# Plain attentions with the norm in the first of four slots, moments one batch further ahead, a bias row added on GpSimd, and the first experts ahead of the last turned batch

## The chip, the cores and the metric

The kernel runs on one core of a Trainium2 chip. The metric is the device time of one execution in microseconds (us), median of several runs. A profiled execution also gives its span, from the first to the last recorded instruction, and what each engine did when.

## The reference: what is computed

`x` is (8, 128, 128) in float32: eight batches of 128 tokens with 128 channels. It goes through four layers, each an attention over a context of the same shape and a feed-forward part, all with a residual. The plain attentions are those of layers 0, 1 and 3; layer 0 has no projections at all:

```python
def _L1_xattn_ref(q, k, v, wq_w, wq_b, wk_w, wk_b, wv_w, wv_b, proj_w, proj_b):
    # 16 heads of 8 channels
    qh = _split_heads(q @ wq_w.T + wq_b)
    kh = _split_heads(k @ wk_w.T + wk_b)
    vh = _split_heads(v @ wv_w.T + wv_b)
    scores = jnp.einsum('bhqd,bhkd->bhqk', qh, kh) / jnp.sqrt(jnp.float32(DEPTH))
    attn = jax.nn.softmax(scores, axis=-1)
    ctx = jnp.einsum('bhqk,bhkd->bhqd', attn, vh)
    return ctx @ proj_w.T + proj_b          # heads merged before

x = x + _L1_xattn_ref(_layernorm(x), ctx_1024, ctx_1024, ...)
x = x + _L1_ffn_ref(_layernorm(x), ...)
```

The feed-forward parts are a ternary gated one (bit0), a mixture of eight experts with gelu, top 2 and a capacity (moe1), an expert choice (ec2), and a second mixture (moe3). The attention of layer 2 keeps only the 32 largest scores of each query (topk attention).

## The kernel before

Each engine's instructions are written out by hand, in one stream for each engine. The streams meet through counting semaphores (`s["xn"]`, `s["sx"]`, ...) with constants from `of(phase, what, b)`; no scheduler changes an order. All of x stays in SBUF as `x_res`, and a phase (attn0, bit0, attn1, moe1, attn2, ec2, attn3, moe3) runs over the eight batches b = 0..7, B = 8, each of which is one tile of 128 tokens.

In a plain attention every engine has a function `step(b, p, has)`, called for b = 0 to 9 by `straight(step, LAG, LAG)`; `p` is the buffer b % 2, and `has(k)` says whether batch b + k exists. A step has four slots, g = 0 to 3, one for each group of four heads (NG = 4). At one time a step does parts of several batches: the norm and the query projection of b + 2, scores and softmax of b, products and output of b - 1 and b - 2. Per slot:

- TensorE (PE): `scores` of the next group (L853, one matmul of 512 columns), `turn_weights` (L944, four transposes of the softmax weights), `products` (L955). Once a step, in some slot: `turn_input` (L820, xn transposed), `project_queries` (L827, eight issues), `turn_back` (L975), `turn_output` (L983), `project_output` (L987).
- VectorE (DVE): the maximum (L2043) and its subtraction (L2051, which counts `sx`). Once a step: bn_stats and bn_aggr (L2062, L2075), the variance plus epsilon `ve` (L2083), `scaled` (L1881, xn from x_res, mean and rstd), the reciprocal of the sums and their use (L2072, L2078, tile `on`). The output is added in `add` for attn0 (L1910, x_res plus on, both in SBUF) and for attn1 and attn3 in two instructions, `add_bias_row` (L1904, the tile `t_row` from PSUM and `bo_row`) and the add of `t_row` to x_res (L2088).
- ScalarE (ACT): the exponential (L1537), copies out of PSUM: transposed weights (L1543), queries (L1496, four; L1493 in attn0), `copy_input` (L1485), products (L1549), onT (L1581).
- GpSimd (POOL): `scale_of` (L579, rstd from ve), `split` (L602 and L605, the queries written in two parts to `q_st` for `scores`), `bring_values` (L615).

A group's scores use the bank `S_BANK[g % 2]`, so scores of group g + 1 wait for `sx` of group g - 1:

```python
pe.wait_ge(s["sx"], of(ph, "sx", b, g + 1 - 2))
```

In attn1's last steps the routing of moe1 is woven in, by numbers of step and slot: `route_turn`, `route_logits`, `route_count` on TensorE, `route_pick` and `route_gates` on VectorE, and the values of attn2 (`values(2)`, eight adds of L1889, which also read PSUM). Then `experts_and_attention` follows: it runs moe1's experts, `inner` (L1074, into `H2_BANK`, gelu on ScalarE L1606) and `outer` (L1103), between the pieces of attn2.

## Time and profile before

| what | us |
|---|---|
| median of 3 runs | 762.78 (761.9 to 763.93) |
| the profiled execution | 761.86 |
| its span | 760.1 |
| busy in it: TensorE | 603.1 |
| VectorE | 590.9 |
| ScalarE | 507.3 |
| GpSimd | 289.7 |

No engine is busy all the time, since phases have different limits. In the trace attn0 runs from 23.4 to about 93, attn1 from 139.7 to 208.7, moe1 with attn2 to 483.5, attn3 from 569.3 to 637, and moe3 to the end. In moe1 with attn2, VectorE searches the 32 largest scores from 236.6 on; in moe3 TensorE is busy 120.7 of 123.0.

### The profile page before, as it was taken

To read this page: it belongs to the slowest core of one execution; us is meant where nothing else is said; L and a number is where in the kernel's file an instruction comes from. 1 tells how busy PE (TensorE), PEld (TensorE's weight loads), DVE (VectorE), ACT (ScalarE), POOL (GpSimd) and SP (SyncE) were. 2 spreads that over 40 slices of the span, in tenths; PEclk is the share of its full clock that TensorE was granted. 3 is DMA by queue.
4 is the path that set the end of the run, shared out by engine and by line. 5 is a ranking of instruction groups with operands and counts; after the bars stand their busy time and mean duration, and the time that the engine had idled before them with its cause. 6 is when DMAs were issued, how large, how long until landed. Compare 5 with 4: busy or idle time off the path is not lost. (4 is left out here: it accounts for less than half of the span.)

```text
span 760.1 us, 16002 instructions
## 1 busy us (share of the span) xinstructions
PE 603.1 (79%) x5147; PEld 491.1 (65%) x5150; DVE 590.9 (78%) x2639; ACT 507.3 (67%) x1102; POOL 289.7 (38%) x367
## 2 busy tenths in 40 slices
PE   6689877799798677777777653635987998999998
PEld 5466533566598566666666532434975667999998
DVE  8989899699716999999999999777458994333332
ACT  7467645588546788787878732111849887877785
POOL 6644111434025777777767674220024430000000
PEclk9689989799989999999999955556999999999999
DMA  4232455722300000000000110000060000000000
GB/s 139 36 47 10 111 182 135 186 42 35 55 2 1 2 1 2 1 2 2 1 1 2 48 55 11 0 0 1 2 223 1 1 2 1 5 5 8 6 5 8
DMA packets 37153, 26.19 MB, mean 34 GB/s; under 512 B 11286, under 2 KB 30798, under 8 KB 37071
## 3 DMA queue, kind: packets, MB, share of 16 engines
q1 hardware_dynamic: 37071, 25.18, 13.9%
q8 instruction: 42, 0.69, 0.4%
q14 instruction: 40, 0.33, 0.1%
HBM read 19.92 MB, written 3.67 MB: 31 GB/s over the span
## 5 line engine op out<-in xcount | busy, mean ns | idle before, releaser
L2188 DVE MATCH_REPLACE8 sb_shared<-sb_v,sb_shared 128x128 f32<-128x128 f32 x512 | 135.8, 279 | 0.0
L579 POOL TENSOR_TENSOR sb_rstd<-sb_ve,sb_minus_half 128x1 f32<-128x1 f32 x48 | 26.9, 562 | 264.4 <-DVE sb_ve L1876 202.1
L2182 DVE MAX8 sb_v<-sb_shared 128x8 f32<-128x128 f32 x512 | 110.8, 281 | 0.2 <-ACT sb_shared L1628 0.2
L1103 PE MATMUL bank<-sb_w,sb_hT 128*128 128x128 f32 x512 | 69.8, 279 | 33.2 <-ACT sb_id_rep L1637 33.2
L1733 ACT ACTIVATE sb_k_part<-bank,sb_b_col 128x128 f32<-128x128 f32 x256 | 70.8, 389 | 26.6 <-PE bank L1257 26.4
L1103 PEld LDWEIGHTS bank<-sb_w,sb_hT 128*128 128x128 f32 x512 | 63.1, 193 | 37.6 <-ACT sb_hT L1606 37.1
L2300 DVE SCALAR_TENSOR_TENSOR sb_x_res<-bank,sb_gates,sb_x_res 128x128 f32<-128x128 f32 x64 | 22.5, 351 | 72.1 <-PE bank L1265 72.1
L1074 PE MATMUL bank<-sb_ctx_tok,sb_w 128*128 128x128 f32 x512 | 70.6, 282 | 1.4 <-DVE sb_x_res L2088 1.4
L2051 DVE TENSOR_TENSOR sb_p_sb<-bank,sb_mx 128x512 f32<-128x512 f32 x96 | 65.8, 685 | 5.4 <-DVE sb_mx L2043 0.5
L1257 PE MATMUL bank<-sb_xnT,sb_w 128*128 128x128 f32 x512 | 68.9, 278 | 0.0
L2043 DVE TENSOR_REDUCE sb_mx<-bank 128x4 f32<-128x512 f32 x96 | 65.3, 680 | 3.6 <-PE bank L853 3.3
L1265 PE MATMUL bank<-sb_w,sb_k_part 128*128 128x128 f32 x512 | 67.1, 275 | 0.0
L1537 ACT ACTIVATE sb_p_sb<-sb_p_sb 128x512 f32<-128x512 f32 x96 | 61.6, 642 | 7.7 <-DVE sb_p_sb L2051 7.6
L1074 PEld LDWEIGHTS bank<-sb_ctx_tok,sb_w 128*128 128x128 f32 x512 | 63.9, 196 | 4.1 <-issue 4.1
L1543 ACT COPY sb_pt_sb<-bank 128x512 f32<-128x512 f32 x96 | 56.9, 593 | 14.0 <-PE bank L944 12.0
L853 PE MATMUL bank<-sb_k_st,sb_q_st 128*128 128x512 f32 x96 | 50.2, 523 | 16.3 <-DVE sb_p_sb L2051 12.3
L1257 PEld LDWEIGHTS bank<-sb_xnT,sb_w 128*128 128x128 f32 x512 | 62.2, 192 | 1.1
L1265 PEld LDWEIGHTS bank<-sb_w,sb_k_part 128*128 128x128 f32 x512 | 62.1, 192 | 0.0
L944 PE MATMUL bank<-sb_ident,sb_p_sb 128*128 128x128 f32 x384 | 61.5, 285 | 0.3 <-ACT sb_p_sb L1537 0.3
L944 PEld LDWEIGHTS bank<-sb_ident,sb_p_sb 128*128 128x128 f32 x384 | 49.7, 146 | 8.9 <-issue 2.8
L637 POOL TENSOR_TENSOR sb_x_res<-sb_x_res,sb_id_rep 128x128 f32<-128x128 f32 x64 | 29.2, 457 | 64.1 <-ACT sb_id_rep L1637 64.1
L646 POOL TENSOR_SCALAR sb_shared<-sb_shared 128x512 f32<-128x512 f32 x31 | 46.4, 1496 | 0.0
(335 smaller groups left out, 1396.5 us busy)
## 6 DMA issues: line engine op xcount, KB each, us to landing
sb_w<-in_L_ffn_w SPq DMA_DIRECT2D x16, 256.0 KB, 4.9
sb_k_st<-key_parts SPq DMA_DIRECT2D x64, 64.0 KB
sb_w<-in_L_ffn_W SPq DMA_DIRECT2D x16, 256.0 KB, 4.4
key_parts<-sb_k_part SPq DMA_DIRECT2D x6, 512.0 KB, 7.4
sb_k_part<-key_parts SPq DMA_DIRECT2D x4, 512.0 KB, 8.0
sb_k_st<-sb_k_part SPq DMA_DIRECT2D x48, 32.0 KB
sb_w<-in_L_ffn_W_down SPq DMA_DIRECT2D x2, 456.0 KB
sb_w<-in_L_ffn_W_up SPq DMA_DIRECT2D x1, 682.0 KB
```

The costliest lines, as they stand in the source:

```text
L944: ins = pe.transpose(PT_BANK[g % 2][:, P * j:P * (j + 1)], p_sb[:, g, j, :], ident[:, :])
L1074: ins = pe.matmul(H2_BANK[e % 2][:, P * c:P * (c + 1)], w1[:, e, P * c:P * (c + 1)], m_xnT[:, b, :], start=True, stop=True)
L1103: ins = pe.matmul(Y_BANK[1][:, 0:D], hT[:, e % 2, c, :], w2[:, e, c, :], start=(c == 0), stop=(c == NC - 1))
L1257: ins = pe.matmul(S_BANK[e % 4][:, P * c:P * (c + 1)], w1[:, e, P * c:P * (c + 1)], xnT[:, p, :], start=True, stop=True)
L1265: ins = pe.matmul(Y_BANK[e3 % 2][:, 0:D], hT3[:, e3 % 4, c, :], w2[:, e3, c, :], start=(c == 0), stop=(c == NC - 1))
L1537: act.activation(flat, flat, ACT.Exp, scale=C).then_inc(s["p"], 1)
L1543: act.copy(pt_sb[:, g % 2, :, :].rearrange("p j k -> p (j k)"), PT_BANK[g % 2][:, :]).then_inc(s["pt"], 1)
L1733: ins = act.activation(hT3[:, e % 4, c, :], S_BANK[e % 4][:, P * c:P * (c + 1)], ACT.Gelu, bias=b1_col[:, e, c:c + 1])
L2043: return own.mark(dve.tensor_reduce(mx[:, g, :], scores, AX, ALU.max))
L2051: dve.tensor_tensor(p_sb[:, g, :, :], scores, mx[:, g, :].unsqueeze(2).to_broadcast([P, GH, P]), ALU.subtract).then_inc(s["sx"], 1)
L2182: found[j] = own.mark(dve.max(v8[:, r, j, rnd, :], src[:, r, j, :]))
L2188: ins = dve.match_replace(sel[:, r, j, :], v8[:, r, j, rnd, :], src[:, r, j, :], TAKEN)
```

## The change

Four things change, all in the plain attentions and what borders on them.

1. VectorE: `scaled` of b + 2 stands at the head of slot 0 instead of in slot 2. The moments that it needs are made one batch further ahead (bn_stats and bn_aggr of b + 3 in slot 1, ve in slot 2), and those of batch 2 in what comes before the phase. In attn1 and attn3 the output is added by one instruction, `add`, in slot 3; the bias row has been added to x_res by GpSimd before.
2. TensorE: `turn_input(b + 2)` closes slot 0 (was: slot 2), and `project_queries(b + 2)` is in halves, groups 0 and 1 at the end of slot 1, 2 and 3 in slot 2 (was: all in slot 3). ScalarE's `copy_input` goes from the end of slot 1 to its head.
3. GpSimd: a step waits for xn of b + 2, adds the bias row to x_res of b + 2 (new), and splits b + 1; then come scale_of(b + 3) and bring_values(b + 1). Before, a step brought values, scaled, and split b + 2.
4. Between attn1 and moe1: `inner` of batch 0, experts 0 and 1, stands ahead of `turn_output` of batch 7, in two banks that are free there, and `values(2)` stands behind `route_gates`.

```diff
+        def inner_bank(b, e):
+            return (PT_BANK[0], O_BANK)[e] if (b, e) in ((0, 0), (0, 1)) else H2_BANK[e % 2]
...
+                    if has(2):
+                        pool.wait_ge(s["xn"], of(ph, "xn", b + 2))
+                        if layer is not None:
+                            output_bias(b + 2)
+                    if b >= 1 and has(1):
+                        split(ph, b + 1, 1 - p)
+                    if has(3):
+                        scale_of(ph, b + 3, 1 - p)
                     if has(1):
                         bring_values(ph, b + 1, 1 - p)
                     if layer is None and b == 0:
                         split_late(HB + 2)
                         split_late(HB + 3)
-                    if has(3):
-                        scale_of(ph, b + 3, 1 - p)
-                    if has(2):
-                        split(ph, b + 2, p)
+                def output_bias(b):
+                    pool.wait_ge(s["xn"], of(ph, "xn", b))
+                    pool.tensor_tensor(xb_of(b), xb_of(b), bo_row[:, layer, :], ALU.add)
...
+                scale_of(ph, LAG, 0)
                 if not scaled:
                     split(ph, 0, 0)
+                if layer is not None:
+                    pool.wait_ge(ld_small, SMALL)
+                    output_bias(0)
                 bring_values(ph, 0, 0)
                 if layer is not None:
-                    scale_of(ph, 2, 0)
+                    output_bias(1)
                 split(ph, 1, 1)
...
-            def project_queries(ph, b, p, to=A_BANK):
+            def project_queries(ph, b, p, to=A_BANK, groups=range(NG)):
                 layer = LAYER.get(ph)
                 pe.wait_ge(s["xnT"], of(ph, "xnT", b))
-                for g in range(NG):
+                for g in groups:
                     w = id_rep[:, g, :, :] if layer is None else wq_rep[:, layer, g, :, :]
                     ins = pe.matmul(to[:, P * g:P * (g + 1)], w.rearrange("p a f -> p (a f)"),
                                     xnT[:, p, :], start=True, stop=True)
-                ins.then_inc(s["q_ps"], 1)
+                if NG - 1 in groups:
+                    ins.then_inc(s["q_ps"], 1)
...
+            def inner(mo, b, e):
+                pe.wait_ge(s["hT"], of(mo, "hT", b, e + 1 - 2))
+                for c in range(NC):
+                    ins = pe.matmul(inner_bank(b, e)[:, P * c:P * (c + 1)], w1[:, e, P * c:P * (c + 1)],
+                                    m_xnT[:, b, :], start=True, stop=True)
+                ins.then_inc(s["h_ps"], 1)
...
-                        if g == 3 and has(2):
-                            project_queries(ph, b + 2, p)
+                        if g == 2 and has(2):
+                            project_queries(ph, b + 2, p, groups=(2, 3))
...
+                            if (b, g) == (B + 1, 1):
+                                pe.wait_ge(ld_moe1, 32 * E)
+                                inner("moe1", 0, 0)
+                                inner("moe1", 0, 1)
...
-                        if g == 2 and has(2):
+                        if g == 0 and has(2):
                             turn_input(ph, b + 2, p)
+                        if g == 1 and has(2):
+                            project_queries(ph, b + 2, p, groups=(0, 1))
...
+                        if (b, g) == (1 - LEAD, 2):
+                            pe.wait_ge(s["x"], of("attn1", "x", B - 1))
+                        if has(kp) and (bp, pair) != (0, 0):
+                            inner(mo, bp, 2 * pair)
...
                             copy_products(b - 1)
+                        if g == 1 and has(2):
+                            copy_input(ph, b + 2, p)
...
-                        if g == 1 and has(2):
-                            copy_input(ph, b + 2, p)
...
+                    q = 1 - p
                     for g in range(NG):
                         if has(0):
                             n = maximum(b, g)
                         if g == 0 and has(2):
+                            scaled(ph, b + 2, p).then_inc(s["xn"], 1)
+                        if g == 1 and has(3):
                             if before:
-                                hold(dve, s["x"], of(before, "x", b + 2))
-                            m = own.mark(dve.bn_stats(stats[:, p, :], xb_of(b + 2)))
-                        if g == 2 and has(2):
-                            scaled(ph, b + 2, p).then_inc(s["xn"], 1)
+                                hold(dve, s["x"], of(before, "x", b + 3))
+                            m = own.mark(dve.bn_stats(stats[:, q, :], xb_of(b + 3)))
                         if g == 3 and has(-2) and layer is not None:
-                            t = add_bias_row(ph, b - 2, p, R_BANK)
+                            add(ph, b - 2, p, R_BANK)
...
-                        if g == 0 and has(2):
+                        if g == 1 and has(3):
                             need_alone(m)
-                            m = own.mark(dve.bn_aggr(mv[:, p, :], stats[:, p, :]))
+                            m = own.mark(dve.bn_aggr(mv[:, q, :], stats[:, q, :]))
                         if g == 0 and has(-2):
                             need(r)
                             dve.tensor_tensor(on[:, p, :].rearrange("p (h d) -> p h d", h=NH), o[:, :, 0:DK],
                                               rden[:, p, :].unsqueeze(2).to_broadcast([P, NH, DK]), ALU.mult)\
                                .then_inc(s["on"], 1)
-                        if g == 0 and has(2):
+                        if g == 2 and has(3):
                             need(m)
-                            dve.tensor_scalar(ve[:, p, :], mv[:, p, 1:2], LN_EPS, None, ALU.add).then_inc(s["var"], 1)
+                            dve.tensor_scalar(ve[:, q, :], mv[:, q, 1:2], LN_EPS, None, ALU.add).then_inc(s["var"], 1)
                         if g == 0 and has(-2) and layer is None:
                             add(ph, b - 2, p, R_BANK)
-                        if g == 3 and has(-2) and layer is not None:
-                            need(t)
-                            dve.tensor_tensor(xb_of(b - 2), xb_of(b - 2), t_row[:, p, :], ALU.add).then_inc(s["x"], 1)
...
-                            if (b, g) == (B + 1, 1):
-                                dve.wait_ge(s["vc"], of(ph, "vc", B - 1))
-                                values(2, bank[0:2])
...
                     route_gates(0)
+                    dve.wait_ge(s["vc"], of(ph, "vc", B - 1))
+                    values(2, bank[0:2])
...
+                    if b == B:
+                        moments("attn1", LAG, 0, (s["x"], of(ph, "x", LAG)))
...
+                    if b == LAG:
+                        moments("attn3", LAG, 0, (s["x"], of(ph, "x", LAG)))
...
+            moments("attn0", LAG, 0)
```

Where rows stand now, on three engines. In what follows sb_ before a name means a tile in SBUF, bank a bank of PSUM; the new kernel's lines are numbered anew. VectorE in a steady step of attn1, before, from bn_aggr in slot 0 to the add of t_row in slot 3:

```order
L2075 BN_AGGR sb_mv<-sb_stats 128x2
L2078 TENSOR_TENSOR sb_on<-bank,sb_rden 128x128
L2083 TENSOR_SCALAR sb_ve<-sb_mv 128x1
L2043 TENSOR_REDUCE sb_mx<-bank 128x4
L2051 TENSOR_TENSOR sb_p_sb<-bank,sb_mx 128x512
L2043 TENSOR_REDUCE sb_mx<-bank 128x4
L1881 TENSOR_SCALAR sb_xn<-sb_x_res,sb_mv,sb_rstd 128x128
L2051 TENSOR_TENSOR sb_p_sb<-bank,sb_mx 128x512
L2043 TENSOR_REDUCE sb_mx<-bank 128x4
L1904 TENSOR_TENSOR sb_t_row<-bank,sb_bo_row 128x128
L2051 TENSOR_TENSOR sb_p_sb<-bank,sb_mx 128x512
L2088 TENSOR_TENSOR sb_x_res<-sb_x_res,sb_t_row 128x128
```

And after, from slot 1 to the head of the next step (L2061 is the maximum, L2069 its subtraction, L1903 `scaled`, L1931 the one add):

```order
L2061 TENSOR_REDUCE sb_mx<-bank 128x4
L2083 BN_STATS sb_stats<-sb_x_res 128x6
L2069 TENSOR_TENSOR sb_p_sb<-bank,sb_mx 128x512
L2094 BN_AGGR sb_mv<-sb_stats 128x2
L2061 TENSOR_REDUCE sb_mx<-bank 128x4
L2069 TENSOR_TENSOR sb_p_sb<-bank,sb_mx 128x512
L2102 TENSOR_SCALAR sb_ve<-sb_mv 128x1
L2061 TENSOR_REDUCE sb_mx<-bank 128x4
L1931 TENSOR_TENSOR sb_x_res<-bank,sb_x_res 128x128
L2069 TENSOR_TENSOR sb_p_sb<-bank,sb_mx 128x512
L2061 TENSOR_REDUCE sb_mx<-bank 128x4
L1903 TENSOR_SCALAR sb_xn<-sb_x_res,sb_mv,sb_rstd 128x128
```

`scaled` stands ahead of slot 0's subtraction, L1904 and L2088 have become L1931, and each of the three moments instructions stands one slot further.

TensorE at the end of attn1, before (L894 is route_logits, L902 and L905 route_count, L1074 inner, L1103 outer; wr and w are weights of the router and the experts, ctx_tok holds the turned norm of moe1):

```order
L894 MATMUL bank<-sb_wr,sb_ctx_tok 128x8 x4
L983 MATMUL bank<-sb_ident,sb_on 128x128
L902 MATMUL bank<-sb_r_mask_b,sb_before_b 128x32
L905 MATMUL bank<-sb_r_mask_b,sb_ones_b 128x24
L905 MATMUL bank<-sb_r_mask_b,sb_ones_b 128x16
L905 MATMUL bank<-sb_r_mask_b,sb_ones_b 128x8
L987 MATMUL bank<-sb_wkvo_T,sb_onT 128x128
L1074 MATMUL bank<-sb_ctx_tok,sb_w 128x128 x8
L1103 MATMUL bank<-sb_w,sb_hT 128x128 x4
```

And after (L919, L904 inner, L1008 turn_output, L927 and L930 route_count, L1012, L1126 outer):

```order
L919 MATMUL bank<-sb_wr,sb_ctx_tok 128x8 x4
L904 MATMUL bank<-sb_ctx_tok,sb_w 128x128 x8
L1008 MATMUL bank<-sb_ident,sb_on 128x128
L927 MATMUL bank<-sb_r_mask_b,sb_before_b 128x32
L930 MATMUL bank<-sb_r_mask_b,sb_ones_b 128x24
L930 MATMUL bank<-sb_r_mask_b,sb_ones_b 128x16
L930 MATMUL bank<-sb_r_mask_b,sb_ones_b 128x8
L1012 MATMUL bank<-sb_wkvo_T,sb_onT 128x128
L1126 MATMUL bank<-sb_w,sb_hT 128x128 x4
```

The eight matmuls of inner stand ahead of route_count and of both parts of batch 7's output; outer follows these directly.

GpSimd in a steady step of attn1, before:

```order
L579 TENSOR_TENSOR sb_rstd<-sb_ve,sb_minus_half 128x1
L602 TENSOR_TENSOR sb_q_st<-sb_qb,sb_one 128x512
L605 TENSOR_TENSOR sb_q_st<-sb_qb,sb_q_st 64x512
L615 COPY sb_v_cur<-sb_v_aug 128x16x9
```

And after, where L728 is the bias row, L605 and L608 split, L582 scale_of:

```order
L728 TENSOR_TENSOR sb_x_res<-sb_x_res,sb_bo_row 128x128
L605 TENSOR_TENSOR sb_q_st<-sb_qb,sb_one 128x512
L608 TENSOR_TENSOR sb_q_st<-sb_qb,sb_q_st 64x512
L582 TENSOR_TENSOR sb_rstd<-sb_ve,sb_minus_half 128x1
L618 COPY sb_v_cur<-sb_v_aug 128x16x9
```

The bias row stands first and needs xn of b + 2, the split of b + 1 follows it, and the row of rstd stands behind the split.

## Rows read from the trace of the kernel before

**Rows 1.** Windows: stretch, length, busy PE, PEld, DVE, ACT, POOL, PEclk, DMA share, GB/s.

```profile
67.07:74.13 7.06, 6.59 (x67) 4.61 (x67) 6.85 (x16) 5.49 (x12) 3.20 (x4) 1.00 0.37 7
139.72:154.18 14.46, 11.83 (x78) 8.19 (x78) 12.82 (x25) 9.29 (x20) 6.33 (x8) 0.70 0.77 187
154.18:183.07 28.89, 27.89 (x276) 19.91 (x276) 28.47 (x66) 24.90 (x62) 12.63 (x16) 1.00 0.21 39
569.29:592.96 23.67, 18.68 (x154) 13.16 (x153) 19.96 (x40) 20.77 (x46) 9.50 (x12) 0.93 0.00 1
592.96:600.56 7.60, 7.28 (x72) 5.17 (x72) 7.22 (x17) 6.60 (x17) 3.19 (x4) 1.00 0.01 2
600.56:614.99 14.43, 14.10 (x138) 9.92 (x138) 13.85 (x34) 12.38 (x31) 6.30 (x8) 1.00 0.01 2
```

**Rows 2.** Timeline of PE in a dense stretch of attn1: start, duration.

```profile
182.44 1.06 PE L827 MATMUL bank<-sb_xnT,sb_wq_rep 128*128 128x128 f32 x8
183.33 0.60 PE L975 MATMUL bank<-sb_ident,sb_oT_sb 128*128 128x128 f32 x4
183.86 0.42 PE L955 MATMUL bank<-sb_pt_sb,sb_v_cur 128*32 128x128 f32 x8
...
185.44 0.50 PE L853 MATMUL bank<-sb_k_st,sb_q_st 128*128 128x512 f32 x1
...
186.66 0.33 PE L983 MATMUL bank<-sb_ident,sb_on 128*128 128x128 f32 x1
186.75 0.47 PE L853 MATMUL bank<-sb_k_st,sb_q_st 128*128 128x512 f32 x1
...
187.94 0.49 PE L987 MATMUL bank<-sb_wkvo_T,sb_onT 128*128 128x128 f32 x2
188.35 0.47 PE L853 MATMUL bank<-sb_k_st,sb_q_st 128*128 128x512 f32 x1
```

**Rows 3.** Timeline of DVE in a steady batch of attn3: start, duration.

```profile
604.50 1.17 DVE L1881 TENSOR_SCALAR sb_xn<-sb_x_res,sb_mv,sb_rstd 128x128 f32<-128x128 f32 x1
```

**Rows 4.** All instructions of L1881 (`scaled`): duration ns min/median/max.

```profile
L1881 DVE TENSOR_SCALAR sb_xn<-sb_x_res,sb_mv,sb_rstd x48: 332/346/1221, 9.4 to 730.9; 128x128 f32<-128x128 f32 x48
```

**Rows 5.** Timeline of POOL in the same batch of attn3.

```profile
604.30 1.28 POOL L605 TENSOR_TENSOR sb_q_st<-sb_qb,sb_q_st 64x512 fp32r<-64x512 f32 x1
```

**Rows 6.** Timeline of POOL ahead of moe1's first add.

```profile
212.15 0.46 POOL L677 TENSOR_TENSOR sb_x_res<-sb_x_res,sb_bias_row 128x128 f32<-128x128 f32 x1
```

**Rows 7.** All instructions of L1910, the add of attn0: duration ns min/median/max.

```profile
L1910 DVE TENSOR_TENSOR sb_x_res<-sb_x_res,sb_on x8: 291/292/1029, 47.9 to 94.9; 128x128 f32<-128x128 f32 x8
```

**Rows 8.** Timeline of ACT in the same batch of attn3.

```profile
601.83 1.17 ACT L1496 ACTIVATE sb_qb<-bank,sb_bq_rep 128x128 f32<-128x128 f32 x4
```

**Rows 9.** Timeline of all engines in attn0, batch 6.

```profile
75.98 1.04 POOL L602 TENSOR_TENSOR sb_q_st<-sb_qb,sb_one 128x512 fp32r<-128x512 f32 x1 [3.32 <-ACT sb_qb L1493]
76.14 1.03 DVE L1910 TENSOR_TENSOR sb_x_res<-sb_x_res,sb_on 128x128 f32<-128x128 f32 x1
```

**Rows 10.** Waits of DVE, 93 to 209, then attn3: total, times, longest.

```profile
DVE sb_x_res L2274 <- PE bank L1202: 4.9, 1, 4.9
...
DVE sb_rden L2072 <- PE bank L975: 2.2, 3, 1.5
...
DVE sb_mx L2043 <- PE bank L853: 1.6, 2, 1.3
```

**Rows 11.** Timelines of PE, DVE and ACT at the end of attn1.

```profile
206.01 1.28 ACT L1606 ACT_TABLE_LOAD   x1
...
206.52 1.67 DVE L1889 TENSOR_TENSOR sb_v_aug<-bank,sb_bv_row 128x128 f32<-128x128 f32 x8
...
206.67 0.21 PE L902 MATMUL bank<-sb_r_mask_b,sb_before_b 128*128 128x32 bf16 x1 [1.90 <-DVE sb_r_mask_b L2016]
...
208.97 3.75 PE L1074 MATMUL bank<-sb_ctx_tok,sb_w 128*128 128x128 f32 x16 [1.41 <-DVE sb_x_res L2088]
212.52 1.37 PE L1103 MATMUL bank<-sb_w,sb_hT 128*128 128x128 f32 x8
```

More of the change, by code:

```diff
@@ L189, in build @@
         onT = sb("onT", [P, 2, D])
-        t_row = sb("t_row", [P, 2, D])
         xp8 = p_sb[:, :, :, :].rearrange("p g j k -> p (g j k)")[:, 0:B * XP].rearrange("p (b w) -> p b w", b=B)
@@ L733, in attention @@
                     pool.memset(k_st[:, :, :, B - 1:B, :].rearrange("p j g b k -> p (j g) (b k)").bitcast(F32), 0.0)                        .then_inc(k0_wiped, 1)
-                    scale_of(ph, 2, 0)
                 straight(step, LAG, LAG)
@@ L1068, in experts_and_attention @@
                 layer = LAYER[at]
-                def inner(b, e):
-                    pe.wait_ge(s["hT"], of(mo, "hT", b, e + 1 - 2))
-                    for c in range(NC):
-                        ins = pe.matmul(H2_BANK[e % 2][:, P * c:P * (c + 1)], w1[:, e, P * c:P * (c + 1)],
-                                        m_xnT[:, b, :], start=True, stop=True)
-                    ins.then_inc(s["h_ps"], 1)
                 def scores(b, p, g):
@@ L1150, in step @@
                             pe.transpose(W2_BANK[:, 0:P], on[:, 1 - p, :], ident[:, :]).then_inc(s["onT_ps"], 1)
-                        if has(kp):
-                            inner(bp, 2 * pair)
+                        if (b, g) == (1 - LEAD, 2):
+                            pe.wait_ge(s["x"], of("attn1", "x", B - 1))
+                        if has(kp) and (bp, pair) != (0, 0):
+                            inner(mo, bp, 2 * pair)
                         if g == 3 and has(-1):
@@ L1163, in step @@
                             scores(b + 1, 1 - p, 0)
+                        if (b, g) == (-1, 2):
+                            turn_input(0, 0)
                         if has(kq):
                             outer(bq, 2 * last + 1)
-                        if (b, g) == (-1, 2):
-                            turn_input(0, 0)
-                        if has(kp):
-                            inner(bp, 2 * pair + 1)
+                        if has(kp) and (bp, pair) != (0, 0):
+                            inner(mo, bp, 2 * pair + 1)
                         if (b, g) == (-1, 2):
@@ L1186, in step @@
                             ins.then_inc(s["pt_ps"], 1)
-                pe.wait_ge(ld_moe1, 32 * E)
-                pe.wait_ge(ld_small, SMALL)
-                pe.wait_ge(s["x"], of("attn1", "x", B - 1))
                 straight(step, LEAD, 1, first=1 - LEAD)
@@ L1605, in gelu @@
                     hold(act, s["y_ps"], of(mo, "y_ps", b, e + 1 - 2))
-                    act.activation(hT[:, e % 2, :, :].rearrange("p c k -> p (c k)"), H2_BANK[e % 2][:, :],
+                    act.activation(hT[:, e % 2, :, :].rearrange("p c k -> p (c k)"), inner_bank(b, e)[:, :],
                                    ACT.Gelu_apprx_tanh).then_inc(s["hT"], 1)
@@ L1900, in normalize @@
                                   rden[:, p, :].unsqueeze(2).to_broadcast([P, NH, DK]), ALU.mult).then_inc(s["on"], 1)
-            def add_bias_row(ph, b, p, bank_o):
-                dve.wait_ge(s["o_ps"], of(ph, "o_ps", b))
-                return own.mark(dve.tensor_tensor(t_row[:, p, :], bank_o[:, 0:D], bo_row[:, LAYER[ph], :], ALU.add))
             def add(ph, b, p, bank_o):
```

## The prediction

> **What bounds the kernel now.** I read the busy time of each engine in stretches first. Batches 2 to 5 of attn1 take 28.89 us from 154.18, so 7.22 each; of these VectorE is busy 28.47, TensorE 27.89, ScalarE 24.90 and GpSimd 12.63, which is 7.12, 6.97, 6.23 and 3.16 a batch [rows 1]. Two engines look full, so I add what TensorE must do in a batch from starts in a dense stretch [rows 2]. The eight issues of the query projection take 182.44 to 183.33, 0.89; the four of turn_back to 183.86, 0.53; one slot of scores, weight transposes and products 185.44 to 186.66, 1.22; turn_output 0.09; project_output 187.94 to 188.35, 0.41. A batch is four slots, one projection, one turn_back, one turn_output, one project_output and one turn_input (another single transpose, 0.09 too): 4.88 + 0.89 + 0.53 + 0.09 + 0.41 + 0.09 = 6.89. VectorE at 7.22 is the bound, TensorE stands 0.33 behind it, and ScalarE a whole microsecond.
>
> Why does VectorE need 7.22? `scaled`, L1881, takes 1.17 at 604.50 [rows 3], where the same form has a minimum of 332 ns and a median of 346 [rows 4]. It ends at 605.67, and GpSimd's second half of split, L605, which ran from 604.30, ends at 605.58 [rows 5]. By their durations about six instructions of each loop are stretched so. So an instruction of 0.34 is held for 0.83 by a GpSimd instruction that began before it.
>
> **The steady loops of attn1 and attn3.** `scaled` goes to slot 0. GpSimd begins a step there with the wait for this very xn, so nothing of it with full-width operands runs beside it, if the former step is finished. Its work in a step is 3.16 plus one bias add, whose nearest row is L677, the same shape, 0.46 [rows 6]: 3.6 of some 7, so it is. VectorE loses 0.83 less. The row add and the x add become one add with one operand in PSUM; an add of this shape lasts 0.29 [rows 7], of which starts overlap some 0.09, so 0.20 less. The three moments instructions only change slots. 7.22 - 0.83 - 0.20 = 6.19 for VectorE; I leave up to 0.15 for gaps that the removed instructions now fill. Either is under TensorE's 6.89, so **TensorE becomes the bound and the batch is worth 0.33, not 1.03**. The halves of the projection take the same 0.89 in all. ScalarE's 6.23 stays under it: copy_input only stands a slot earlier, and its wait for the turned input falls away.
>
> What is late next? On GpSimd the split of batch b+1 now stands behind the wait for xn and the bias add. It also waits for ScalarE's copy of the queries, which ended 601.83 + 1.17 = 603.00 [rows 8] in the batch that began at 600.56 [rows 1], so 2.44 into it; the bias add is over before that. The two halves take 1.04 and 1.28 [rows 5, 9], with a gap 2.4, so the split ends about 4.9 into the batch. TensorE wants scores of b+1 in slot 3, whose L853 lasts 0.50 [rows 2]; with the hand-over that is about 0.65 before the next batch begins on VectorE, 6.2 in. There is 1.2 to 1.3 of cover; without it each microsecond over would be paid in each batch.
>
> attn1, from [rows 1]: batches 2 to 5 take 28.89, at 6.89 each 27.56, so -1.3. Batches 0 and 1 take 14.46 with 0.70 of full clock and VectorE busy 12.82; its gaps are 1.64. With the projection in halves and two slots sooner most of them go, and so does one stretched `scaled`: I take -1.2, between 0 (TensorE at half clock holds it) and -2. Batches 6 and 7 and the tail lose the row adds: -0.3. Sum -2.8, bounds -1 and -4 (4 x 0.6, should TensorE's starts close up to 6.6, with the other two terms).
>
> attn3: batches 0 to 2 take 23.67 with VectorE busy 19.96 [rows 1]. Its waits in attn3 are 1.6 for scores and 2.2 for turn_back's output [rows 10], both behind the whole projection, but ScalarE has 20.77 of these 23.67, and has the same work after. I take -1.3 (0 to -2.2). Batch 3: 7.60 [rows 1] - 6.89 = 0.71. Batches 4 and 5: 2 x 0.33. End: one add less in the chain to moe3, 0.2. Sum -2.8, bounds -1.2 and -4.
>
> The moments of batch 2 move to where VectorE idles: before attn1 that is bit0's last step (L2274 waits 4.9 for TensorE [rows 10]), before attn3 the expert choice's end. Nothing there.
>
> **attn0** has no bias; it gains least and may lose. VectorE was busy 6.85 of 7.06 in a steady batch and TensorE 6.59 [rows 1]. It stays free of the stretched `scaled` (about 0.6), so some 6.5 to 6.65. But GpSimd's split(b+1) is now the first thing of a step. It starts when ScalarE has copied the queries, as the one at 75.98 did, 1.85 into the batch begun at 74.13; and at 76.14 VectorE's x add with both inputs in SBUF, 0.29 in the median [rows 7], took 1.03 beside it [rows 9]. Of eight such adds the trace has one stretched; the new order puts every steady one there. I call the loss d, 0.2 to 0.74, and take 0.3, since VectorE's add comes 0.1 to 0.5 sooner or later than that one. 6.6 + 0.3 = 6.9 against 7.06: -0.2 for each of four batches, between -0.5 and +0.3. The Trainium skill, "SBUF — State Buffer", section "Who interferes with whom", speaks against the change here: a tensor_tensor whose inputs both lie in SBUF contends with GpSimd's reads, and who issues first keeps the ports for the whole instruction. The trace agrees in that one add; by the rule alone, with GpSimd always first by a little, the four batches would be +0.3 each. At the start, moments of batch 2 stand before split_first on a VectorE without gaps: 0.6 later. quantize_weights of batch 0 then meets GpSimd's late splits in another order, worth 0.5 either way. attn0 in all: **+0.3**, -1 to +2.5.
>
> **From attn1 to moe1.** TensorE idles 1.90 before route_count at 206.67 and 1.41 before L1074 at 208.97, where it waits for the x add, itself behind values(2), 1.67 [rows 11]. Then 16 issues of inner take until 212.52, and inner and outer alternate. Now inner(0,0) and inner(0,1) stand behind route_logits, at about 204.5, in the idle time; 3.55 at the half clock of the rows, 1.8 at the pace of 0.89 for eight. Values(2) goes behind the gates, so x is added at about 207. ScalarE's table load ends at 207.3 at the earliest (206.01 + 1.28), GELU follows with 0.6, and outer(0,0) begins at about 208.7: 212.52 - 208.7 = 3.8. Everything behind it to VectorE's search is TensorE without gaps, and the search on VectorE then moves as a whole. Bounds: -2.0, if inner takes the half clock and pushes route_count and the x add, and -4.2. GpSimd's first adds are still tied to the statistics behind values(2), but they trail the experts. I take **-3.8**.
>
> **Sum**, against the profiled execution: 761.9 + 0.3 - 2.8 - 3.8 - 2.8 = 752.8. The median of before is 0.9 above its profiled execution, so 753.7.
>
> **The rivals.**
> *The loops gain little.* If TensorE's projection in halves costs more than one piece, the loops are worth -2.5 instead of -5.6, and if every attn0 add is held (+0.3 a batch, as at 76.14) attn0 +1 or more: 762.8 - 2.5 - 3.8 + 1 = 757.5. For it: TensorE busy 6.97 of 7.22 already; against: that busy time contains waits, as the starts show. 0.14.
> *The transition does not pay.* inner at the half clock pushes route_count; then -1.5 in place of -3.8: 756. For it: L1074 itself ran at 3.55 for 16. Against: 1.9 of idle takes 1.8. 0.12.
> *VectorE and TensorE both drop further* (batches at 6.5): 12 batches at 6.5 instead of 6.89, -4.7, 749. Against: the sum of starts. 0.06.
> *Slower: the split comes too late.* If GpSimd, behind wait and bias, ends it more than 1.3 later than I worked out, scores of the next batch wait on it. From 1.6 on the batches lose, since 0.33 is to spare; at 2.5, each of some 13 batches costs 1.2 - 0.33 more than now, and the transition still pays: 762.8 + 11 - 3.8 = 770. For it: the cover rests on one start of ScalarE's copy. Against: 3.6 of work in 6.9. 0.04.
> *It does not do what it says*: `scaled` at slot 0 meets another GpSimd instruction, such as bring_values of the former step (0.32, done 0.3 to 0.6 before). Then the loops stay, but for the one add, and the transition pays: 762.8 - 3.8 - 1 = 758. 0.04.
>
> **How the numbers follow.** Likeliest case 0.60: 753.7. Of its terms together I let each go only part of the way to its lower end: -1 - 3.5 - 4.2 - 3.5 from 762.8 is 750.6. The range goes below that to hold the third rival, and above the first two and the last, with about 1.5 for their own spread: 748.5 to 759.5. A measurement of this kernel tells 0.3%, 2.3 us, from no change: faster needs under 760.5. Slower has the split's case, 0.04; within 0.3% are the upper end of the rivals, 0.06; faster 0.90.
>
> **What would show it.** In the profile after: `scaled` at 0.34 throughout attn1 and attn3; VectorE with gaps of about 0.5 a batch there, waiting for TensorE's scores, and TensorE without any; batches of 6.9. attn0's x add at 0.5 to 1.0. L1126, the outer of after, first at 208.7 less the gain so far. Wrong would be: VectorE's gaps end on GpSimd's split, or a batch under 6.5, or the search beginning less than 5 sooner than before.

## The result and the profile after

The changed kernel takes 758.78 us (median of 5 runs, 757.32 to 758.88) against 762.78 (761.90 to 764.15, 5 runs): ratio 0.9939, 95% interval 0.9925 to 0.9953. Measured once more beside a second set of runs it took 757.89 against 763.05, ratio 0.9937 (0.9916 to 0.9957). The forecast was 753.7 with 748.5 to 759.5: the sign and the range held, and about half of the expected gain came (4.0 and 5.2 in the two measurements, where 9.1 was forecast). The profiled execution has a span of 757.1, 3.0 less than before.

Where the 3.0 came from shows in the starts of VectorE's maxima and searches in both traces:

| start of | before | after | moved |
|---|---|---|---|
| attn0, last maximum | 86.3 | 85.5 | -0.8 |
| attn1, first maximum | 139.7 | 139.7 | 0.0 |
| attn1, last maximum | 195.8 | 193.2 | -2.5 |
| the search of attn2 | 236.6 | 231.9 | -4.7 |
| its last row | 479.8 | 475.5 | -4.3 |
| attn3, first maximum | 569.3 | 566.8 | -2.4 |
| attn3, last maximum | 626.2 | 623.1 | -3.1 |

There is a gain in attn1 and in the handover (from attn1's last maximum to the search of attn2). None of attn0's reaches attn1. From the end of the search to attn3, the expert choice, 1.9 is lost, though the change does not touch it, and attn3 gains only 0.6. The windows of the changed kernel that answer to [rows 1] (length, then busy PE, PEld, DVE, ACT, POOL, the granted clock, DMA share, GB/s):

```profile
66.17:73.49 7.32, 7.06 (x69) 4.70 (x67) 6.94 (x13) 5.91 (x13) 2.64 (x3) 1.00 0.37 16
139.70:152.46 12.76, 10.77 (x80) 7.75 (x80) 11.77 (x25) 9.19 (x20) 7.39 (x11) 0.79 0.77 186
152.46:180.75 28.29, 27.30 (x279) 20.01 (x278) 24.69 (x58) 25.19 (x62) 14.08 (x19) 1.00 0.24 48
566.85:591.20 24.35, 19.03 (x161) 13.83 (x160) 18.18 (x39) 21.66 (x48) 11.52 (x18) 0.93 0.00 1
591.20:598.13 6.93, 6.62 (x70) 4.85 (x69) 6.20 (x16) 6.17 (x16) 3.65 (x5) 1.00 0.01 2
598.13:611.98 13.85, 13.25 (x138) 9.70 (x137) 12.18 (x29) 12.34 (x31) 6.75 (x9) 1.00 0.01 2
```

A steady batch takes 6.93 instead of 7.22. In attn1's batches 2 to 5 VectorE is busy 24.69 of 28.29, before 28.47 of 28.89. All `scaled` together, as in [rows 4] (minimum, median, maximum in ns):

```profile
L1903 DVE TENSOR_SCALAR sb_xn<-sb_x_res,sb_mv,sb_rstd x48: 323/341/1828, 9.4 to 727.8; 128x128 f32<-128x128 f32 x48
```

and the waits in the steady batches, TensorE in attn1, then VectorE in attn3 (total, times, longest):

```profile
PE bank L836 <- ACT sb_qb L1518: 0.9, 3, 0.3
```

```profile
DVE sb_x_res L1931 <- PE bank L1012: 1.3, 2, 0.7
```

TensorE waits in turn_input, 0.3 in three of the four batches, for ScalarE's copy of the queries, because both use bank 6. VectorE waits 0.7 a batch for project_output ahead of its one add, and not for scores, where the prediction had put its gaps. The held `scaled` is gone from the steady batches; one of 0.67 is left in attn1's first step, and the longest, 1.83, at attn0's start.

attn0, answering to [rows 9]: GpSimd's split, VectorE's add, and then the end of attn0.

```profile
68.20 1.04 POOL L605 TENSOR_TENSOR sb_q_st<-sb_qb,sb_one 128x512 fp32r<-128x512 f32 x1 [2.20 <-issue]
```

```profile
68.23 1.17 DVE L1928 TENSOR_TENSOR sb_x_res<-sb_x_res,sb_on 128x128 f32<-128x128 f32 x1
```

```profile
92.56 1.67 DVE L1911 TENSOR_TENSOR sb_v_aug<-bank,sb_bv_row 128x128 f32<-128x128 f32 x8 [1.13 <-DMA sb_bo_row<-in_L_xattn_bo]
```

The add begins 0.03 after the split and takes 1.17. Of the steady batches the adds at 68.2 and 75.5 are held, 1.17 and 0.85; those at 55.1, 61.7 and 82.5 take 0.29. One batch earlier the add is the first by 0.04, and it is the split that is longer, 1.16 instead of 1.04:

```profile
61.65 0.29 DVE L1928 TENSOR_TENSOR sb_x_res<-sb_x_res,sb_on 128x128 f32<-128x128 f32 x1
```

```profile
61.69 1.16 POOL L605 TENSOR_TENSOR sb_q_st<-sb_qb,sb_one 128x512 fp32r<-128x512 f32 x1 [2.21 <-issue]
```

What attn0 still gained, 0.8, is gone when attn1 starts. In this trace VectorE waits 1.13 for the last of the small loads in between.

The handover, answering to [rows 11], TensorE and then ScalarE:

```profile
201.94 2.03 PE L904 MATMUL bank<-sb_ctx_tok,sb_w 128*128 128x128 f32 x16
...
206.35 1.87 PE L1126 MATMUL bank<-sb_w,sb_hT 128*128 128x128 f32 x8 [1.42 <-ACT sb_hT L1628]
208.01 1.92 PE L904 MATMUL bank<-sb_ctx_tok,sb_w 128*128 128x128 f32 x8
209.72 1.20 PE L1126 MATMUL bank<-sb_w,sb_hT 128*128 128x128 f32 x8
210.75 1.06 PE L904 MATMUL bank<-sb_ctx_tok,sb_w 128*128 128x128 f32 x8
211.65 1.06 PE L1126 MATMUL bank<-sb_w,sb_hT 128*128 128x128 f32 x8
```

```profile
204.40 1.28 ACT L1628 ACT_TABLE_LOAD   x1
205.70 1.08 ACT L1628 ACTIVATE sb_hT<-bank 128x512 f32<-128x512 f32 x2
```

inner ran in the former idle time at full pace (201.94 to 203.81), the table load ends at 205.68, and outer begins at 206.35, 6.17 sooner than 212.52 in [rows 11]. Then eight issues take 1.66 and 1.71 instead of 0.9: the granted clock is at its half, 1.2 GHz, from 206.6 to 210.0, after 1.42 of idle time.

### The profile page after: what moved, and what is told of

Same layout as the page of the kernel before. It is cut to its first block and busy times, and to the rows that moved or that the text cites. A ratio compares the mean times of both kernels' runs of the same rounds, so it can differ in the third digit from the quotient of the medians.

```text
span 757.1 us, 16017 instructions
## 1 busy us (share of the span) xinstructions
PE 601.2 (79%) x5147; PEld 491.9 (65%) x5150; DVE 579.2 (77%) x2623; ACT 507.5 (67%) x1102; POOL 297.5 (39%) x383
## 5 line engine op out<-in xcount | busy, mean ns | idle before, releaser
L582 POOL TENSOR_TENSOR sb_rstd<-sb_ve,sb_minus_half 128x1 f32<-128x1 f32 x48 | 27.2, 567 | 220.2 <-DVE sb_ve L1898 207.1
L1126 PE MATMUL bank<-sb_w,sb_hT 128*128 128x128 f32 x512 | 71.1, 283 | 34.6 <-ACT sb_id_rep L1659 33.2
L1126 PEld LDWEIGHTS bank<-sb_w,sb_hT 128*128 128x128 f32 x512 | 64.2, 195 | 39.2 <-ACT sb_hT L1628 38.7
L2061 DVE TENSOR_REDUCE sb_mx<-bank 128x4 f32<-128x512 f32 x96 | 65.5, 682 | 7.6 <-PE bank L870 7.4
L2069 DVE TENSOR_TENSOR sb_p_sb<-bank,sb_mx 128x512 f32<-128x512 f32 x96 | 66.8, 696 | 5.8 <-DVE sb_mx L2061 0.5
L904 PE MATMUL bank<-sb_ctx_tok,sb_w 128*128 128x128 f32 x512 | 69.7, 280 | 0.0
L904 PEld LDWEIGHTS bank<-sb_ctx_tok,sb_w 128*128 128x128 f32 x512 | 63.1, 194 | 2.5 <-issue 2.4
```

What stands on the lines that cost most here:

```text
L904: ins = pe.matmul(inner_bank(b, e)[:, P * c:P * (c + 1)], w1[:, e, P * c:P * (c + 1)], m_xnT[:, b, :], start=True, stop=True)
L1126: ins = pe.matmul(Y_BANK[1][:, 0:D], hT[:, e % 2, c, :], w2[:, e, c, :], start=(c == 0), stop=(c == NC - 1))
L2061: return own.mark(dve.tensor_reduce(mx[:, g, :], scores, AX, ALU.max))
L2069: dve.tensor_tensor(p_sb[:, g, :, :], scores, mx[:, g, :].unsqueeze(2).to_broadcast([P, GH, P]), ALU.subtract).then_inc(s["sx"], 1)
```

## The experiments

The theory after this reading, A, has four parts. TensorE bounds the loops at 6.9 once `scaled` is free. The handover loses 1.6 of its 3.8 to the clock. The new places of turn_input and the projection hurt in the first batches of attn3. And short drops of the clock, not work, took the rest. The rivals are told with each run. "The changed kernel" is compared by its two measurements, 758.78 and 757.89, ratios 0.9939 and 0.9937. The code below is shortened.

### The norm alone

```diff
 # kernel before, VectorE
+if g == 0 and has(2): scaled(ph, b + 2, p)     # was g == 2
+if g == 1 and has(3): bn_stats, bn_aggr of b + 3   # was g == 0, b + 2
```

> The kernel before with only VectorE's norm moved: scaled of b+2 in slot 0, its moments one batch further ahead; projection in one piece in slot 3, bias row on VectorE, handover to moe1 as before. Theory A (the freed scaled is what the loops gained, and TensorE's 6.9 is the new bound): batches 3 to 5 of attn1 at 6.9 as in the changed kernel, attn1 shorter by 2 to 2.6, attn3 by 1 to 2.5 since its first batches keep the old order on TensorE, in all 758 to 760. Rival B (the halves of the projection or the bias on GpSimd are needed): batches stay at 7.1 to 7.2, and the time within 1 us of before.

762.14 against 763.09, ratio 0.9984 (0.9971 to 0.9998). Batches take 7.12, and both this and the time, 0.95 under before, are what rival B had. Its reason, the halves or the bias on GpSimd, is not borne out by two runs further down. VectorE is free, but TensorE now has a wait a batch, in turn_back:

```profile
PE bank L975 <- ACT sb_oT_sb L1549: 0.6, 2, 0.3
```

It stands right behind the whole projection and waits for ScalarE's copy of the products. So the freed `scaled` alone brings 0.10 of the 0.30; the rest comes with the new order.

### The handover as before

```diff
 # changed kernel
-inner("moe1", 0, 0); inner("moe1", 0, 1)   # ahead of batch 7's output
+# both behind the wait for x of batch 7; values(2) in slot (B + 1, 1) again
```

> The changed kernel with the handover from attn1 to moe1 as before (inner of batch 0 behind the last x, values(2) ahead of it). Theory A (the handover gained 2.1 of the 3.8 forecast): 760.5 to 761.5, the search of VectorE later by 2. Rival B (the handover is worth nothing, since TensorE runs its first experts at half clock either way): within 0.7 of the changed kernel, 758 to 759.5.

757.25 against 763.09, ratio 0.9921 (0.9904 to 0.9937): not slower than the changed kernel. From attn1's last maximum to the search it takes 40.1 (before 40.8, changed 38.7), so the handover is worth 1.4 in the trace. In the time it is not shown, and rival B's "within 0.7" holds by the medians. What can hide it is the clock: this execution has no drop late in the expert choice or in attn3, and there takes 77.5 and 14.0 for what took the changed kernel 79.2 and 15.4. The window of attn3's batches 0 and 1:

```profile
565.49:579.50 14.01, 9.74 (x88) 7.13 (x87) 11.50 (x25) 13.10 (x29) 7.87 (x13) 1.00 0.01 1
```

One profile cannot say how often that happens.

### The old slots in attn3's first two steps

```diff
+late = ph == "attn3" and b < 2
-if g == 2 and has(2): project_queries(..., groups=(2, 3))
+if g == 3 and has(2) and late: project_queries(ph, b + 2, p)   # turn_input in slot 2
```

> The changed kernel, but steps 0 and 1 of attn3 with turn_input in slot 2, the projection whole in slot 3 and copy_input at the end of slot 1, as before. Theory A (the new order on TensorE waits there for a ScalarE that has the key placement on top): batches 0 to 2 of attn3 in 22.5 to 23.5 instead of 24.4, time 1 to 1.8 under the changed kernel. Rival B (ScalarE's work alone sets them): 24.4 stays within 0.3, no difference in time.

757.89 against 763.09, ratio 0.9925 (0.9908 to 0.9941). The first three batches take 5.77, 7.65 and 10.56, 24.0 in all, where the changed kernel has 7.32, 8.09 and 8.95, 24.4. The first gains 1.5 and the third gives it back. Theory A fell on this point: the total stays within 0.4, close to what rival B had, and in the changed kernel ScalarE is busy 21.66 of 24.35 there.

### Filling the idle time ahead of outer

```diff
+if (b, g) == (1 - LEAD, 1):
+    for _k in range(12):           # 6 in the second run
+        pe.matmul(PT_BANK[1][:, 0:P], ident[:, :], ident[:, :], start=True, stop=True)
```

> The changed kernel with 12 matmuls on TensorE ahead of outer(0,0), into a bank nobody reads, in the place of its 1.42 of idle time before L1126. Theory A (the idle time lets the clock fall to its lower level at 206.6, which costs 1.6 on the first two groups): the granted clock stays full there, the search starts 1.3 to 1.7 sooner, time 757 to 757.8. Rival B (the clock falls for another reason, or the time goes elsewhere): the clock falls as before, and the search starts 0 to 0.5 later.

> The changed kernel with 6 matmuls ahead of outer(0,0) instead of the 12 of the run before; these took 2.68 in an idle time of 1.42, six take 1.34. Theory A (the clock falls because of that idle time): the clock stays full and the search starts 1.3 sooner after attn1's last maximum than with twelve, 37.0 behind it instead of 38.3. Rival B: the clock falls as in the changed kernel, 38.7 behind.

Twelve: 756.44 against 763.09, ratio 0.9920 (0.9896 to 0.9944). Six: 757.03 against 763.05, ratio 0.9927 (0.9911 to 0.9942). In both the clock stays full from 203 to 215. The search starts 38.35 and 38.34 behind attn1's last maximum, 0.3 sooner than in the changed kernel. With twelve A's 1.3 to 1.7 is missed, but accounted for: 1.6 of the clock less 1.3, since the matmuls took 2.7 where 1.4 was idle. With six it is 1.3 short, and one row of the trace with six says why:

```profile
205.85 1.50 PE L1176 MATMUL bank<-sb_ident 128*128 128x128 f32 x12
207.43 1.16 PE L1126 MATMUL bank<-sb_w,sb_hT 128*128 128x128 f32 x8
208.43 1.06 PE L904 MATMUL bank<-sb_ctx_tok,sb_w 128*128 128x128 f32 x8
...
212.35 1.13 PE L1126 MATMUL bank<-sb_w,sb_hT 128*128 128x128 f32 x8 [1.08 <-ACT sb_id_rep L1662]
```

outer stands 1.08 at 212.35 for the buffer that GpSimd's first add must empty. That add waits for the statistics, and these stand behind values(2), 1.66 on VectorE. So TensorE at full clock only reaches the next wait sooner.

That the idle time makes the clock fall is not shown by these two runs alone. The run with the queries' copy first, below, has no such matmuls and the same idle time, and there the clock stays full from 203 to 215 all the same:

```profile
205.24 1.16 PE L1126 MATMUL bank<-sb_w,sb_hT 128*128 128x128 f32 x8 [1.42 <-ACT sb_hT L1628]
```

Its search starts 38.35 behind, as with the six. Of the six profiles with the new handover and no added matmuls the clock falls there in five; of the five with them, in none.

### The changed kernel once more

> The changed kernel once more, unchanged, on the chip of the runs beside it, for their comparison and a second profile. Theory A (the two short drops of the granted clock at 551 and 572 are a matter of where TensorE's idle times fall in this kernel): both are there again, expert choice takes 79.2 from the end of the search to its first add, and the time is 758 to 759. Rival B (they come and go from one execution to the next): this profile may lack them, and then attn3 is 1.3 to 1.5 shorter.

757.89 against 763.05, ratio 0.9937; single runs from 756.04 to 760.83. Its profile has a span of 754.3, 2.8 less than the first one of the same kernel. Both traces from the end of the search to the first add of the expert choice, and batches 0 and 1 of attn3, first the changed kernel, then this run:

```profile
475.50:554.70 79.20, 51.87 (x455) 44.22 (x452) 47.40 (x176) 31.40 (x64) 7.05 (x6) 0.67 0.08 22
566.85:582.25 15.40, 11.32 (x88) 8.36 (x87) 11.69 (x24) 13.30 (x29) 7.87 (x13) 0.89 0.00 1
```

```profile
475.80:552.30 76.50, 49.16 (x457) 41.71 (x454) 47.09 (x177) 30.21 (x62) 7.04 (x6) 0.72 0.06 18
564.30:579.56 15.26, 11.29 (x88) 8.22 (x87) 11.69 (x25) 13.31 (x29) 7.86 (x13) 0.89 0.00 0
```

The drop at 551 is gone (0.72 of full clock instead of 0.67, 76.5 instead of 79.2), that at 569 is there (0.89, 15.3 for the two batches). Of the 2.7 between the two, 1.2 lies where the drop at 551 was, in the last stretch ahead of the add (13.4 against 12.2), and 1.5 ahead of it, where the long stretch at half clock ends at 524.0 in one trace and at 521.6 in the other, there with a break from 497.7 to 501.2. Rival B holds for the first drop, A for the second: one profile of this kernel cannot tell 2 us.

### The queries' copy ahead of the exponential

```diff
 # ScalarE, slot 3
+if g == 3 and has(2): copy_queries(ph, b + 2, p)
 if has(0): weights(b, g)
-if g == 3 and has(2): copy_queries(ph, b + 2, p)
```

> The changed kernel, and ScalarE's copy of the queries stands ahead of the exponential of slot 3 instead of behind it. Theory A (of the 6.92 of a steady batch 0.30 is TensorE's wait in turn_input for that copy, and TensorE has 6.6 of work): batches of 6.6 to 6.7 in attn1 and attn3, time 3 to 4 under the changed kernel. Rival B (6.89 is TensorE's work): 6.9 stays, the wait goes elsewhere, time within 1. Rival C (ScalarE's exponential is now late and holds products): batches over 7.

754.74 against 763.05, ratio 0.9888 (0.9871 to 0.9906), 3.2 under the changed kernel. Steady batches take 6.68, as A had it. In attn1's batches 2 to 5:

```profile
152.26:179.67 27.41, 27.40 (x280) 20.26 (x278) 24.62 (x58) 24.78 (x62) 13.96 (x19) 1.00 0.45 87
```

TensorE is busy 27.40 of 27.41 and waits for nothing. So its work is 6.68 or less, and the 6.89 that was added from starts held at least 0.2 of spacing. The split of attn0 also starts sooner, so the adds from 62 on take 0.29 to 0.33, and the batches there come down to 6.45.

### The bias row back on VectorE

```diff
-add(ph, b - 2, p, R_BANK)                       # and no output_bias on GpSimd
+t_row = bank + bo_row; x_res = x_res + t_row    # two instructions, as before
```

> The changed kernel with the bias row back on VectorE, in two instructions, and no bias add on GpSimd. Theory A (VectorE has 0.58 of idle time in a batch, ahead of its add): batches stay at 6.92, time within 0.7 of the changed kernel. Rival B (the one add is part of what the batch gained): batches of 7.1, 1.5 to 2.5 longer.

758.12 against 763.05, ratio 0.9939 (0.9916 to 0.9962). Batches of 6.92 and 6.93: no difference, as A had it. Its first batches of attn3 are in full clock:

```profile
475.90:553.70 77.80, 50.47 (x458) 42.86 (x454) 47.38 (x177) 30.24 (x62) 7.05 (x6) 0.69 0.06 18
565.70:579.73 14.03, 9.76 (x88) 7.14 (x87) 11.51 (x25) 13.11 (x29) 6.29 (x8) 1.00 0.00 0
```

They take 14.0 for the two instead of 15.4 and 15.3. The runs with the old handover and with twelve matmuls, whose attn3 is that of the changed kernel, take 14.0 at full clock too, so 1.3 to 1.4 is what the drop costs.

### The projection in one piece, in slot 2

```diff
-if g == 1 and has(2): project_queries(..., groups=(0, 1))
-if g == 2 and has(2): project_queries(..., groups=(2, 3))
+if g == 2 and has(2): project_queries(ph, b + 2, p)
```

> The changed kernel with the projection of a batch in one piece in slot 2 instead of halves in slots 1 and 2. Theory A (what the order on TensorE gained over the norm alone, 7.12 to 6.92, is that the projection no longer stands right ahead of turn_back and its wait for the copied products; halves as such are worth little): 6.9 to 7.0 in attn1 and attn3. Rival B (the halves matter, since eight issues in a row make VectorE wait for scores): 7.1 or more, 1.5 to 3 us in all.

757.79 against 763.21, ratio 0.9935 (0.9914 to 0.9955). Batches of 6.92. So the halves as such are worth nothing in the steady loops. Between the norm alone, 7.12, and this run lie the projection's slot with that of turn_input, copy_input's place, GpSimd's order and the one add, of which the one add and the bias row are worth nothing by the run above. That it is the projection leaving slot 3 is read from the wait in turn_back, and was not run by itself.

### Mending the handover, and the early bias row

```diff
 # early queries, 6 matmuls ahead of outer(0, 0), and on VectorE
-route_gates(0); values(2, bank[0:2]); route_stats(...); route_moments(HB, B)
+route_gates(0); route_stats(...); route_moments(HB, B); values(2, bank[0:2])
 # second run also, on SyncE ahead of the key placement
+sp.dma_start(bv_row[:, 0, :], ...).then_inc(ld_bv, 16)
```

> The changed kernel with the queries' copy ahead of the exponential, 6 matmuls ahead of outer(0,0), and values(2) behind the statistics of moe1's second half. Theory A (with the clock kept, the handover is held by GpSimd's first adds, which wait for the statistics behind values(2), 1.66): the search starts 37.3 or less behind attn1's last maximum (the changed kernel 38.7, with the six matmuls alone 38.4), time about 1.3 under the run with the queries' copy alone, 753 to 754. Rival B (another buffer holds outer there): 38.4 stays.

> The kernel of the run before, and the one bias row that VectorE waits for at the end of attn0 is loaded ahead of the others, with a semaphore of its own. Theory A (attn0's gain of 0.8, with the early queries 1.7, was lost in VectorE's wait of 1.13 for that load): attn1 starts 1 to 1.7 sooner, time 1 to 1.5 less. Rival B (the ternary layer ends when TensorE or a load lets it, whatever attn0 saves): attn1 starts within 0.3, no difference.

The first: 754.26 against 763.21, ratio 0.9887 (0.9868 to 0.9906). The search starts 37.1 behind attn1's last maximum, as A had it, and outer and inner follow each other at 0.9:

```profile
204.09 1.50 PE L1176 MATMUL bank<-sb_ident 128*128 128x128 f32 x12
205.67 1.16 PE L1126 MATMUL bank<-sb_w,sb_hT 128*128 128x128 f32 x8
206.67 1.06 PE L904 MATMUL bank<-sb_ctx_tok,sb_w 128*128 128x128 f32 x8
...
209.35 1.06 PE L1126 MATMUL bank<-sb_w,sb_hT 128*128 128x128 f32 x8
```

With the early queries alone the clock was full too and it was 38.35, so the 1.2 is put down to the place of values(2). The median is 0.5 under that of the early queries alone, not 1.3: the gain in the place is shown, the one in time is not. The second: 753.70, ratio 0.9878 (0.9858 to 0.9898), attn1 starts at 139.4, without the early row at 139.3. That is what rival B had, but the pair does not test it: the trace without the early row has no wait for the load either. Over all runs attn1 starts at 139.5 to 140.2 in the five traces of this order on TensorE with a wait of 1.0 us or more for the load, and at 139.2 to 140.1 in those without one. At the end of the ternary layer VectorE waits 4.2 to 4.3 for TensorE in the changed kernel and in both of these.

### Filling attn3's first step

```diff
# the kernel of the mended handover, without the early bias row
+if ph == "attn3" and b == 0 and g < 2:
+    for _k in range(4 + 2 * g):
+        pe.matmul(O_BANK[:, 0:P], ident[:, :], ident[:, :], start=True, stop=True)
```

> The kernel with the mended handover (early queries, 6 matmuls ahead of outer(0,0), values(2) behind the statistics), and 4 and 6 more matmuls on TensorE in the two idle stretches of attn3's first step (1.09 ahead of turn_input, 1.47 ahead of the projection), into a bank nobody reads there. Theory A (the granted clock falls some 5 into attn3 because TensorE idles in that step, and this costs its first two batches 1.4): the clock stays full there, batches 0 and 1 take 6.4 to 6.6 and 7.4 to 7.5 instead of 7.06 and 8.10, time 1 to 1.5 under the kernel without them. Rival B (the drop is tied to something else, such as the copies ahead of it): the drop stays near 567, the batches too.

751.87 against 763.14, ratio 0.9852 (0.9832 to 0.9872), the fastest kernel of all. TensorE in the first step, with the fillers L1077, and the window of batches 0 and 1:

```profile
564.21 1.05 PE L1077 MATMUL bank<-sb_ident 128*128 128x128 f32 x8
565.46 0.30 PE L836 MATMUL bank<-sb_ident,sb_xn 128*128 128x128 f32 x1 [0.20 <-ACT sb_qb L1524]
...
565.84 1.50 PE L1077 MATMUL bank<-sb_ident 128*128 128x128 f32 x12
567.47 0.71 PE L843 MATMUL bank<-sb_xnT,sb_wq_rep 128*128 128x128 f32 x4
```

```profile
563.30:577.31 14.01, 12.08 (x108) 9.50 (x107) 11.39 (x25) 13.10 (x29) 7.86 (x13) 1.00 0.01 1
```

The clock stays full and the two batches take 14.0. The median is 2.4 under the kernel of the mended handover, and its single runs (751.31 to 753.07) lie under all of that one's (753.15 to 755.40). The gain in time is shown, its cause is not. Attn3 also took 14.0 at full clock in the run with the old handover, whose TensorE had the same two idle times there (1.09 and 1.47) and no added matmuls. And against the trace of the mended handover the 1.15 less in these batches comes with 0.96 more in the expert choice (88.3 against 87.3), so that both together gain 0.2. The larger part of the difference lies behind attn3, where the kernel of the mended handover, like the one with the early queries alone, has another drop of the clock, from 625, and needs 1.3 more to the end. From 624 to 632, first that kernel, then this one:

```profile
624.00:632.00 8.00, 6.75 (x40) 6.20 (x40) 3.85 (x21) 5.30 (x17) 0.55 (x1) 0.79 0.01 2
```

```profile
624.00:632.00 8.00, 6.68 (x52) 5.90 (x53) 4.16 (x22) 6.31 (x22) 0.55 (x1) 1.00 0.01 2
```

Why that drop is gone, no run shows.

## Why the forecast was half right

**VectorE's held `scaled` as the cause: right, but not enough.** 0.83 were freed in each batch, and the batch went from 7.22 to 6.93 where 6.89 was forecast. The norm alone gave 7.12, so a part that I costed at nothing, the new order around the projection, carried two thirds of it. The halves and the one add carried nothing.

**TensorE as the new bound at 6.89: right in effect, wrong in make-up.** It is at most 6.68 of work and a wait for the copied queries, and that the sum came out at 6.93, so near to 6.89, is luck. The prediction had TensorE without any gap, and VectorE waiting for scores; it waited for project_output. The 6.6 that I had named for starts that close up was nearer to TensorE's work.

**attn1, -2.8: measured -2.5.** Batches 0 and 1 gave 1.7 instead of 1.2, 2 to 5 gave 0.6 instead of 1.3, since batch 2 takes 7.49.

**attn0, +0.3: measured 0.0 at attn1's start.** The collision came twice, 0.88 and 0.56, not in each batch. The add was held where it began 0.03 behind the split, and not where it began 0.04 ahead of it. The Trainium skill, "SBUF — State Buffer", section "Who interferes with whom", says that the order of issue decides who blocks, and the trace agrees. The start of attn0 costs 1.0 more, where I had 0.6 (batch 1 begins at 37.0 instead of 36.0), and the batches behind it give 1.8 back. The 0.8 that is left did not reach attn1; where it went stays open.

**From attn1 to moe1, -3.8: measured -2.1 in the trace, and nothing in the medians.** outer came 3.7 sooner relative to attn1, as forecast. The step that failed is "Everything behind it to VectorE's search is TensorE without gaps": without gaps, but for 3.4 us at half the clock, which I had only weighed for inner ahead of it. By the sign I had set, a search that begins less than 5 sooner, it was wrong: 4.7. The wait on GpSimd's first adds, which I had dismissed with "they trail the experts", was the next limit, as the run with six matmuls shows. The two overlap: with the clock full the search starts 38.3 behind attn1, and with values(2) moved as well 37.1, which is 3.7 less than the 40.8 of before.

**attn3, -2.8: measured -0.6.** Batches 3 to 5 gave 1.25 of the 1.4 forecast. The term that failed is that of batches 0 to 2: forecast -1.3, measured +0.7 (24.4 against 23.7). Their clock costs 1.4, measured as 15.4 with the drop and 14.0 without. At full clock the three take 23.0 to 23.2, but the 23.7 of before has a drop of its own (0.93 of full clock), so what the change itself brings there is not shown. That ScalarE has little room is argued from its 21.66 of 24.35.

**That nothing is lost in between: wrong.** The expert choice lost 1.9 in the first profile, 1.2 of it in the drop at 551, and in its second profile the same kernel had no such drop. The Trainium skill, "TensorE: Matmul & The Clock Gate", section "What's actually happening", says that how many matmuls run at the lower clock at a kernel's start differs from run to run of the same kernel; the two profiles show the like in the middle of one (half clock from 551.3 to 554.8 in one alone). The rival "the transition does not pay", 756, had the right mechanism, the half clock, in a place one step too early. The range held because it was wide enough for these two and for the loops, not because its terms came out.

**Slower by a late split: did not occur.** TensorE has no wait for GpSimd in any steady batch.

## What to carry to other kernels

An instruction that is held by another engine is worth freeing, but look at once for what the next engine waits for in the same batch: here the last 0.24 lay in the place of one ScalarE copy, and gave more than the whole handover. Idle times of 1.1 to 1.5 us on TensorE can cost more than they last, since the clock fell behind them in most profiles, though not in all. A few matmuls into an unused bank, no more than fill the gap, went with a clock that stayed full each time; at the handover this brought 0.3, because another wait stood right behind. A sum of stage gains needs the clock of every stage beside it, and a gain under 2 us needs several profiles of both kernels: a drop that is missing in one stage can turn up in the next.

## What the runs showed of the hardware

- TensorE's granted clock fell to 1.2 GHz from 206.6 to 210.0, behind 1.42 us of idle time after several shorter ones. With 1.5 or 2.84 us of matmuls in that place it did not, and in one profile without them, with the same 1.42, it did not either.
- The drops are not the same in two executions of one kernel: at 551 in one and not in the other, worth 1.2 of 2.7 us of difference in the expert choice. Some of them hit stages in which TensorE waits anyhow (244, inside the search) and cost nothing that shows.
- VectorE and GpSimd with operands in SBUF: a VectorE add begun 0.03 us behind GpSimd's instruction took 1.17 us instead of 0.29; begun 0.04 us ahead of it, it took 0.29, and GpSimd's took 1.16 instead of 1.04.
- A table load took 1.28 us, and GELU began 0.02 behind its end.
